# Reordering the stretch between the last images and the expert pairs: VectorE's queue for images 13 to 15 and the first expert lists, and TensorE's counts

## The chip, the cores and the metric

One core of a Trainium2 chip runs the whole program. The metric is the device time of one execution in microseconds (us), the median of the runs. The engines named below are TensorE (PE in the profile; PEld is its weight load), VectorE (DVE), ScalarE (ACT), GpSimd (POOL) and SyncE (SP, which here only issues DMAs). Each engine works through its own instruction queue in order; semaphores order the engines against each other.

## The reference, cut to what matters

Sixteen images are turned into patch tokens, joined with text tokens (325 rows of 192 per image, 5,200 rows in all), put through one linear attention with a decay mask, and then through a mixture of experts with a shared expert:

```python
h = concat(tokens(x), txt)
h = h + attn(layernorm(h))
x = layernorm(h)
sig = sigmoid(x @ Wg.T)                      # 128 experts
topk_idx = top_k(sig + e_bias, 6)            # 6 experts for each token
w = 2.5 * sig[topk_idx] / sum(sig[topk_idx])
# each expert takes its first 192 tokens: gather, gate/up, silu * up, down, times w, scatter-add
routed = sum over experts
shared = (silu(x @ Wsg) * (x @ Wsu)) @ Wsd   # hidden width 928
out = h + routed + shared
```

## The kernel before, in words

The program has three stages. **Images**: one step per image, image n + 1's attention beside image n's routing. **The stretch between**: the end of images 13 to 15, the first three chunks of rows of the shared expert (208, 384 and 384 rows; AHEAD), and the lists of the first experts. **Pairs**: a loop over pairs of active experts, each with one more chunk of the shared expert; one last chunk and the end follow. Every product in float32 is made of products of a high part (rounded by ScalarE) and a low part (the difference, by VectorE), so for each operand TensorE waits first for ScalarE and then for VectorE.

The order in each engine's queue is written out by hand, in one block for each engine; nothing plans it. The change touches only the stretch between, in the blocks of TensorE (from L1402) and of VectorE (from L1886). `last` is image 15. The pieces that matter:

- `turn` (L1157) transposes the normalised rows of an image with TensorE. For the second norm (n2) it writes bank 4, and waits until ScalarE has read the counts of an earlier image out of that bank. `split_turned` (L1549) makes the low part of the attention input on VectorE, `query` (L1173) uses it; `query_lo_A`, `query_lo_B` (L1602, L1606) make the low parts of the query for `score` (L1195).
- `residual`, `residual_stats`, `aggr` (L1588, L1598, L1541) add the attention to the rows and make the statistics of the second norm; GpSimd makes the reciprocal root from them, ScalarE the normalised rows (`normed`).
- `choices`, `best_of`, `chosen_of` (L1617, L1624, L1638): the biased scores, the six best of each token and the mask of chosen experts. `choose` is the three in a row. `running_counts` (L1224, TensorE) counts the chosen tokens of each expert along the image, `counts` (L867, ScalarE) reads that, `count_full` (L1668, VectorE) uses the total.
- For chunk o, piece m of eight: `s_up` (L1340, TensorE: gate and up product), `s_silu` (ScalarE), `s_mul` (L1850, VectorE: gate times up), `s_hi_part` (ScalarE), `s_lo_part` (L1862, VectorE), then `s_down` (L1358, TensorE) for each tile of rows, whose first tile waits piece by piece for the low parts; `s_half` (ScalarE) and `s_sum` (VectorE) take the result out of its bank.
- After the last count VectorE ranks the active experts and writes their `order`. SP then loads, in queue order, the counts of experts 0 and 1, image 15's weights to memory, the gate/up weights and the down weights of experts 0 and 1.
- The list of expert n: `slot_images` (L1779, VectorE), `count_rows` (L1289, TensorE), `slots` (L1789, VectorE, twice: half h of the mask), `slot_tokens` (L1795, VectorE). GpSimd's `get_tokens` (L743) waits for it, copies the indices and issues two gathers (L754); `turn_rows` (L1297, TensorE) transposes what they bring, between the second and the third piece of chunk 2.
- `load_first`, `load_more` (L485, L489) load a register from a table in SBUF; each engine's sequencer does its own.

The wait of the turn that the prediction follows:

```python
wait(pe, sig_ready, n)
wait(pe, ct_ready, n if counted is None else counted)   # counts of image n - 1 are read
```

Of the kernel before, what the change touches and what calls it, by code (L numbers as in the profile page):

```python
# [59 lines left out]
AHEAD = ((0, 208, 2), (208, WIDTH, 3), (208 + WIDTH, WIDTH, 3))  # L60
BASE = 208 + 2 * WIDTH
ALONE = 1
# [50 lines left out]
def build(nc, xp, txt, wtok, wgu, wdn, wsg, wsu, wsd, w_first, c_base, c_late,  # L113
# [5 lines left out]
    with ExitStack() as ctx:  # L119
# [382 lines left out]
        with nc.Block() as block:  # L502
# [622 lines left out]
            def _(pe):  # L1125
# [59 lines left out]
                def value(n):  # L1185
                    wait(pe, h1_ready, n)
                    for t in range(3):
                        r, o = TL[t], t * 128
                        data = (n1["hiA"][:, o:o + r], n1["loA"][:, o:o + r], n1["st"][:, o:o + r])
                        ps = pv_ps[0:r, t * D:(t + 1) * D] if t < 2 else pv2_ps[0:r, 0:D]  # L1190
                        mm = split_product(ps, data, [qv_hi[:, h, MC:MC + D] for h in range(2)],
                                           [qv_lo[:, h, MC:MC + D] for h in range(2)])
                    mm.then_inc(v_mm, 1)

                def score(n):  # L1195
                    pe.wait_ge(q_lo_ready, 2 * n + 2)
                    passes = ((n1["hiA"], qA_hi), (n1["hiA"], qA_lo), (n1["loA"], qA_hi), (n1["st"], qB_hi), (n1["st"], qB_lo))
                    for t in range(3):
                        r, o = TL[t], t * 128
                        for i, (x, q) in enumerate(passes):  # L1200
                            mm = pe.matmul(sc_ps[t][0:r, :], x[:, o:o + r], q[:, o:SP], start=i == 0, stop=i == 4)  # L1201
                        mm.then_inc(sc_mm, 1)
# [21 lines left out]
                def running_counts(n):  # L1224

                    pe.wait_ge(chosen_ready, n + 1)
                    for t in range(3):
                        o = t * 128
                        mm = pe.matmul(count_bank(n)[:, o:SP], chosen[0:TL[t], t, :], cum[0:TL[t], t, o:SP], start=t == 0, stop=t == 2)
                    mm.then_inc(ct_mm, 1)  # L1230
# [58 lines left out]
                def count_rows(j, n, h):  # L1289

                    wait(pe, le_ready, 4 * j + 2 * n + h)
                    if h == 0:
                        pe.wait_ge(image_ready, 2 * j + n + 1)
                    pe.matmul(cnt_ps[0:CH, 0:SP], image[:, h * CH:(h + 1) * CH], counts[n % 2][:, :],
                              start=True, stop=True).then_inc(cnt_mm, 1)
# [62 lines left out]
                def s_down(o, width, tiles, t, alone=False, parts=range(SM), bank_free=None):  # L1358
                    r = width // tiles
                    rows = slice(t * r, (t + 1) * r)  # L1360

                    if t != 1 and (alone != END or t == 0):
                        wait(pe, s_rows_ready, tiles_before(o) + max(t - 1, 0))
                    if bank_free is not None:
                        wait_apart(pe, passed, bank_free)
                    bank = down_bank(t, alone)
                    for m in parts:
                        if m == FM:
                            break
                        if t == 0:  # L1370
                            pe.wait_ge(s_lo_ready, SM * o + m + 1)
                        pe.matmul(bank[0:r, 0:2 * D], s_in_hi[:, m, rows], s_dn[:, m, :], start=m == 0, stop=False)  # L1372
                        pe.matmul(bank[0:r, 0:D], s_in_lo[:, m, rows], s_dn[:, m, 0:D], start=False, stop=False)  # L1373
                    if FM not in parts:
                        return
                    if t == 0:
                        pe.wait_ge(s_lo_ready, SM * o + SM)
                        pe.wait_ge(s_end_ready, o + 1)
                    mm = pe.matmul(bank[0:r, 0:D], s_last[:, rows], s_dl[:, :], start=False, stop=alone != END)
                    if alone != END:  # L1380
                        mm.then_inc(sd_mm, 1)
# [27 lines left out]
                s_up(0, data, width, 0, PACKED, PACKED_FREE[0])  # L1409
                query(last)  # L1410
                value(last)
                running_counts(last - 2)
                score(last)
                turn(n2, last - 1)
                attend(last)
                logits(last - 1)
# [12 lines left out]
                s_up(1, data_1, AHEAD[1][1], 0, ALONE, 3)  # L1429
                pe.wait_ge(s_inter_ready, 5)  # L1430
                s_down(0, width, tiles, 0, PACKED, range(4))
                running_counts(last)
                s_up(1, data_1, AHEAD[1][1], 1, ALONE, 7)
                s_down(0, width, tiles, 0, PACKED, range(4, SM))
                pe.wait_ge(set_dve, 1)
                pe.wait_ge(keep_in, 64)
# [32 lines left out]
                s_up(2, data, width, 5, ALONE)  # L1469
                count_rows(0, 2, 0)  # L1470
                s_up(2, data, width, 6, ALONE)
                count_rows(0, 2, 1)
                more_k = load_more(pe, act_n)
                s_up(2, data, width, 7, ALONE)
                for t in range(tiles):
                    s_down(2, width, tiles, t, ALONE)
# [44 lines left out]
            def _(dve):  # L1521
# [364 lines left out]
                last = B - 1  # L1886
                _, width, tiles = AHEAD[0]
                residual(last - 1)
                residual_stats(last - 1)
                aggr(n2, last - 1)  # L1890
                split_turned(last)
                choose(last - 2)
                query_lo_A(last)
                query_lo_B(last)
                decay(last)
                count_full(last - 2)
                chosen_weights(last - 2)
# [17 lines left out]
                s_mul(0, width, 4, PACKED)  # L1915
                weight_sums(last - 1)
                count_full(last - 1)
                choices(last)
                best_of(last)
                chosen_of(last)  # L1920
                s_lo_part(0, width, 3)
                s_mul(0, width, 5, PACKED)
                s_lo_part(0, width, 4)
                s_mul(0, width, 6, PACKED)
                s_lo_part(0, width, 5)
                s_mul(0, width, 7, PACKED)
                s_lo_part(0, width, 6)
# [41 lines left out]
                slots(0, 0, 0)  # L1969
                s_mul(1, width, 6, ALONE)  # L1970
                s_lo_part(1, width, 5)
                slots(0, 0, 1)
                slot_tokens(0, 0)
                s_mul(1, width, 7, ALONE)
                s_lo_part(1, width, 6)
                s_lo_part(1, width, 7)
                gu_low(0, 0, 0)
                s_sum(1, width, tiles, 0, ALONE)
                gu_low(0, 0, 1)
# [10 lines left out]
                for m in range(2, SM):  # L1990
                    s_mul(2, width, m, ALONE)
                    s_lo_part(2, width, m - 1)
                    if m == 2:
                        slots(0, 1, 0)
                    if m == 3:
                        slots(0, 1, 1)
                        slot_images(0, 2)
                        slot_tokens(0, 1)
                    if m in (5, 6):
                        slots(0, 2, m - 5)  # L2000
                s_lo_part(2, width, SM - 1)
                slot_tokens(0, 2)
                first_k = load_first(dve, act_n)
                for t in range(tiles):
# [163 lines left out]
```

## Time and profile before

| | us |
|---|---|
| median of 3 runs | 655.39 |
| the runs | 654.05, 655.39, 657.38 |
| the profiled execution | 654.27 |
| its span, first to last instruction | 652.4 |

| engine | busy us | share of the span |
|---|---|---|
| PE (matmul) | 639.1 | 98% |
| PEld (weight load) | 618.1 | 95% |
| DVE | 505.6 | 77% |
| ACT | 377.5 | 58% |
| POOL | 223.6 | 34% |

The images end at about 240 us from the start of the span, the pair loop begins at about 292. In a timeline each line gives the start, the duration, the engine, the line of the kernel, the operation and its operands (result<-sources), and in brackets the time for which the engine stood idle before it and the instruction whose end released it. Durations of neighbours on one engine overlap by their pipelines: the time to the next start is what one costs. A matmul's listed end is modelled, so a busy TensorE can still be waiting for a short time. The row "DMA to landing" of a view of one line gives the least, the median and the most time from issue to arrival of the DMAs issued in the window.

### The profile page before, as it was taken

How to read it: one execution, taken by the hardware profiler on the slowest of the kernel's cores; microseconds unless marked ns; L12 is line 12 of the kernel's file. 1: busy time of each engine (PE TensorE's matmuls, PEld its weight loads, DVE VectorE, ACT ScalarE, POOL GpSimd, SP SyncE). 2: the span in 40 equal slices, each digit the busy share in tenths (PEclk: the TensorE clock that was granted, in tenths of full speed). 3: DMA queues.
4: the chain of work that ended last, by engine and by line, in shares of the span. 5: the costliest groups of instructions: out<-in, count | busy, mean ns of one | idle time of the engine just before them, and what ended most of it. 6: DMA issues, size and time to landing. Idle time of an engine off the chain costs nothing.

```text
span 652.4 us, 17464 instructions
## 1 busy us (share of the span) xinstructions
PE 639.1 (98%) x4877; PEld 618.1 (95%) x4878; DVE 505.6 (77%) x1553; ACT 377.5 (58%) x893; POOL 223.6 (34%) x326
## 2 busy tenths in 40 slices
PE   7999999999999999999999999999999999999997
PEld 7999999999999888889999999999999999999997
DVE  2568888888888888767878787878787878787863
ACT  1467676767766676535555555646464646464643
POOL 3233323333243210220343434343434343434340
PEclk9999999999999999999999999999999999999999
DMA  8356444555543333613454454545363635454452
GB/s 238 119 175 191 150 151 146 150 163 167 160 137 120 98 109 80 145 41 79 105 121 108 108 120 94 132 94 128 81 130 78 142 79 130 98 113 115 107 121 54
DMA packets 75044, 79.54 MB, mean 122 GB/s; under 512 B 6489, under 2 KB 66793, under 8 KB 75018
## 3 DMA queue, kind: packets, MB, share of 16 engines
q1 hardware_dynamic: 61498, 64.55, 33.4%
q0 software_dynamic: 11760, 12.31, 12.6%
q10 hardware_dynamic: 1760, 2.39, 1.2%
q8 instruction: 10, 0.16, 0.1%
q14 instruction: 16, 0.13, 0.1%
HBM read 51.91 MB, written 19.32 MB: 109 GB/s over the span
## 4 chain that ended last, share of the span: by engine, by line
PE 87%; DVE 5%; DMA 3%; issue 2%; ACT 1%; POOL 1%; ACTq 0%; DVEq 0%; POOLq 0%; SPq 0%
PE bank L1355 24%; PE bank L1320 12%; PE bank L1372 7%; PE bank L1131 6%; PE bank L1152 5%; PE bank L1212 4%; PE bank L1201 4%; PE bank L1373 3%; PE bank L1182 3%; PE bank L1334 2%; PE bank L1335 2%; PE bank L1336 2%; PE bank L1167 1%; PE bank L1170 1%; DMA base<-c_base 1%
## 5 line engine op out<-in xcount | busy, mean ns | idle before, releaser
L1859 DVE TENSOR_TENSOR s_inter<-s_gate,bank 128x384 f32<-128x384 f32 (+1 forms) x112 | 60.2, 539 | 43.4 <-PE bank L1355 35.0
L1372 PE MATMUL bank<-s_dn,s_in_hi 128*128 128x384 f32 (+1 forms) x287 | 87.6, 367 | 1.0 <-DVE s_in_lo L1867 1.0
L968 ACT ACTIVATE s_gate<-bank 128x384 f32<-128x384 f32 (+1 forms) x112 | 53.3, 477 | 58.1 <-PE bank L1355 58.1
L764 POOL DMA_INDIRECT result<-y_rows,put_idx x40 | 66.5, 1662 | 54.9 <-DVE y_rows L1846 39.3
L1355 PE MATMUL bank<-all_hiA,s_hi 128*128 (+4 forms) x210 | 73.8, 351 | 1.4 <-DVE s_inter L1859 1.3
L1373 PE MATMUL bank<-s_dn,s_in_lo 128*128 128x192 f32 (+1 forms) x287 | 72.1, 251 | 0.0
L1355 PE MATMUL bank<-all_B,s_hi 128*128 (+4 forms) x210 | 70.2, 334 | 0.0
L1355 PE MATMUL bank<-all_B,s_lo 128*128 (+4 forms) x210 | 70.2, 334 | 0.0
L1355 PE MATMUL bank<-all_loA,s_hi 128*128 (+4 forms) x210 | 70.0, 333 | 0.0
L1355 PE MATMUL bank<-all_hiA,s_lo 128*128 (+4 forms) x210 | 69.8, 332 | 0.0
L960 ACT ACTIVATE gate<-bank 116x192 f32<-116x192 f32 x80 | 26.5, 331 | 66.7 <-PE bank L1320 66.4
L1372 PEld LDWEIGHTS bank<-s_dn,s_in_hi 128*128 128x128 f32 (+1 forms) x287 | 53.8, 187 | 2.2 <-DVE s_in_lo L1867 1.8
L1373 PEld LDWEIGHTS bank<-s_dn,s_in_lo 128*128 128x128 f32 (+1 forms) x287 | 54.5, 190 | 0.0
L754 POOL DMA_INDIRECT x_rows<-yw_rows,get_idx x46 | 44.1, 959 | 27.3 <-POOL get_idx L750 20.3
L1867 DVE TENSOR_TENSOR s_in_lo<-s_inter,s_in_hi 128x384 fp32r<-128x384 f32 (+1 forms) x98 | 52.6, 537 | 0.7 <-ACT s_in_hi L976 0.6
L836 ACT ACTIVATE y<-h,shift,rstd 128x192 f32<-128x192 f32 (+4 forms) x96 | 45.5, 538 | 11.4 <-POOL shift L684 11.2
L976 ACT ACTIVATE s_in_hi<-s_inter 128x384 fp32r<-128x384 f32 (+1 forms) x98 | 49.5, 505 | 2.9 <-DVE s_inter L1859 2.9
L1822 DVE TENSOR_TENSOR gu_lo<-raw_gu,gu_hi 128x928 fp32r<-128x928 f32 x42 | 46.9, 1117 | 1.0 <-ACT gu_hi L942 1.0
L1334 PE MATMUL bank<-down_hi,inter_hi 116*96 116x192 f32 x160 | 42.5, 266 | 0.0
L1320 PE MATMUL bank<-x_st,gu_lo 128*116 128x192 f32 x160 | 42.4, 265 | 0.0
L1320 PE MATMUL bank<-x_loA,gu_hi 128*116 128x192 f32 x160 | 42.4, 265 | 0.0
L1320 PE MATMUL bank<-x_hiA,gu_lo 128*116 128x192 f32 x160 | 42.3, 264 | 0.0
(242 smaller groups left out, 2116.7 us busy)
## 6 DMA issues: line engine op xcount, KB each, us to landing
raw_gu<-wgu SPq DMA_DIRECT2D x22, 464.0 KB, 3.7
raw_gu<-wgu SPq DMA_DIRECT2D x44, 232.0 KB, 4.9
patches<-xp SPq DMA_DIRECT2D x14, 588.0 KB, 4.4
down_w<-wdn SPq DMA_DIRECT2D x22, 348.0 KB
result<-s_rows POOLq DMA_DIRECT2D x12, 288.0 KB, 7.0
result<-h SPq DMA_DIRECT2D x16, 192.0 KB
yw_rows<-y SPq DMA_DIRECT2D x16, 192.0 KB
all_hiA<-y_hiA SPq DMA_DIRECT2D x16, 162.5 KB, 2.6
```

The costliest lines, as they stand in the source:

```text
L764: pool.indirect_dma_start(acc[:, :], bass.IndirectOffsetOnAxis(ap=put_idx[:, h:h + 1], axis=0), y_rows[:, h, :], None, compute_op=ALU.add) ...
L836: ins = act.activation(c["y"][0:r, t, 0:cols], h[0:r, t, 0:cols], ACT.Identity, bias=c["shift"][0:r, t:t + 1], scale=c["rstd"][0:r, t:t + 1])
L968: act.activation(s_gate[m % 2][0:r, 0:width], up_banks(m, alone)[0][0:r, 0:width], ACT.Silu).then_inc(s_gate_ready, 1)
L976: act.activation(s_in_hi[:, m, 0:width], s_inter[m % 2][:, 0:width], ACT.Copy).then_inc(s_hi_ready, 1)
L1320: mm = pe.matmul(ps, w, x[:, :], start=i == 0, stop=i == 4)
L1334: pe.matmul(ps, inter_hi[:, m, rows], w_hi[:, m, :], start=m == 0, stop=False)
L1355: mm = pe.matmul(ps[0:r, 0:width], w, x, start=i == 0, stop=i == 4)
L1372: pe.matmul(bank[0:r, 0:2 * D], s_in_hi[:, m, rows], s_dn[:, m, :], start=m == 0, stop=False)
L1373: pe.matmul(bank[0:r, 0:D], s_in_lo[:, m, rows], s_dn[:, m, 0:D], start=False, stop=False)
L1822: dve.tensor_tensor(gu_lo[n % 2][:, h, :], raw_gu[n % 2][:, h, :], gu_hi[n % 2][:, h, :].bitcast(F32), ALU.subtract).then_inc(gu_split, 1)
L1859: dve.tensor_tensor(s_inter[m % 2][0:r, 0:width], s_gate[m % 2][0:r, 0:width], up, ALU.mult).then_inc(s_inter_ready, 1)
L1867: dve.tensor_tensor(lo_part, s_inter[m % 2][0:r, 0:width], hi_part.bitcast(F32), ALU.subtract).then_inc(s_lo_ready, 1)
```

## The change

Only the order of calls in two queues changes; no instruction is added or removed. On TensorE: `running_counts` of image 13 goes behind `score` of image 15; `running_counts` of image 15 goes behind the second piece of chunk 1; the register load `load_more` goes ahead of the second half count of expert 2. On VectorE: `split_turned` of image 15 goes ahead of image 14's statistics; the two query rests of image 15 go ahead of `best_of` and `chosen_of` of image 13; the low part 3 of chunk 0 goes ahead of image 15's `choices` and `best_of`, and its `chosen_of` behind the product of piece 6; expert 0's second mask and slot list go behind chunk 1's last low part; expert 1's slot list goes one piece later; expert 2's second mask goes behind chunk 2's last low part.

```diff
--- before.py
+++ after.py
@@ -1409,8 +1409,8 @@
                 s_up(0, data, width, 0, PACKED, PACKED_FREE[0])
                 query(last)
                 value(last)
+                score(last)
                 running_counts(last - 2)
-                score(last)
                 turn(n2, last - 1)
                 attend(last)
                 logits(last - 1)
@@ -1429,8 +1429,8 @@
                 s_up(1, data_1, AHEAD[1][1], 0, ALONE, 3)
                 pe.wait_ge(s_inter_ready, 5)
                 s_down(0, width, tiles, 0, PACKED, range(4))
+                s_up(1, data_1, AHEAD[1][1], 1, ALONE, 7)
                 running_counts(last)
-                s_up(1, data_1, AHEAD[1][1], 1, ALONE, 7)
                 s_down(0, width, tiles, 0, PACKED, range(4, SM))
                 pe.wait_ge(set_dve, 1)
                 pe.wait_ge(keep_in, 64)
@@ -1469,8 +1469,8 @@
                 s_up(2, data, width, 5, ALONE)
                 count_rows(0, 2, 0)
                 s_up(2, data, width, 6, ALONE)
+                more_k = load_more(pe, act_n)
                 count_rows(0, 2, 1)
-                more_k = load_more(pe, act_n)
                 s_up(2, data, width, 7, ALONE)
                 for t in range(tiles):
                     s_down(2, width, tiles, t, ALONE)
@@ -1886,12 +1886,14 @@
                 last = B - 1
                 _, width, tiles = AHEAD[0]
                 residual(last - 1)
+                split_turned(last)
                 residual_stats(last - 1)
                 aggr(n2, last - 1)
-                split_turned(last)
-                choose(last - 2)
+                choices(last - 2)
                 query_lo_A(last)
                 query_lo_B(last)
+                best_of(last - 2)
+                chosen_of(last - 2)
                 decay(last)
                 count_full(last - 2)
                 chosen_weights(last - 2)
@@ -1915,13 +1917,13 @@
                 s_mul(0, width, 4, PACKED)
                 weight_sums(last - 1)
                 count_full(last - 1)
+                s_lo_part(0, width, 3)
                 choices(last)
                 best_of(last)
-                chosen_of(last)
-                s_lo_part(0, width, 3)
                 s_mul(0, width, 5, PACKED)
                 s_lo_part(0, width, 4)
                 s_mul(0, width, 6, PACKED)
+                chosen_of(last)
                 s_lo_part(0, width, 5)
                 s_mul(0, width, 7, PACKED)
                 s_lo_part(0, width, 6)
@@ -1969,11 +1971,11 @@
                 slots(0, 0, 0)
                 s_mul(1, width, 6, ALONE)
                 s_lo_part(1, width, 5)
-                slots(0, 0, 1)
-                slot_tokens(0, 0)
                 s_mul(1, width, 7, ALONE)
                 s_lo_part(1, width, 6)
                 s_lo_part(1, width, 7)
+                slots(0, 0, 1)
+                slot_tokens(0, 0)
                 gu_low(0, 0, 0)
                 s_sum(1, width, tiles, 0, ALONE)
                 gu_low(0, 0, 1)
@@ -1995,10 +1997,12 @@
                     if m == 3:
                         slots(0, 1, 1)
                         slot_images(0, 2)
+                    if m == 4:
                         slot_tokens(0, 1)
-                    if m in (5, 6):
-                        slots(0, 2, m - 5)
+                    if m == 5:
+                        slots(0, 2, 0)
                 s_lo_part(2, width, SM - 1)
+                slots(0, 2, 1)
                 slot_tokens(0, 2)
                 first_k = load_first(dve, act_n)
                 for t in range(tiles):
```

## Rows read from the trace of the kernel before

**Rows 1.** The page's first part, TensorE: busy us, share, instructions; then its weight load.

```profile
PE 639.1 (98%) x4877; PEld 618.1 (95%) x4878; DVE 505.6 (77%) x1553; ACT 377.5 (58%) x893; POOL 223.6 (34%) x326
```

**Rows 2.** Windows: length, busy us of PE, PEld, DVE, ACT, POOL, then clock, DMA share, GB/s.

```profile
218.00:226.50 8.50, 7.03 (x59) 6.29 (x56) 6.61 (x27) 5.07 (x14) 1.75 (x4) 1.00 0.29 92
240.00:252.00 12.00, 11.16 (x77) 9.96 (x76) 9.97 (x42) 7.48 (x22) 0.00 (x0) 1.00 0.20 67
270.00:281.00 11.00, 11.00 (x68) 10.82 (x67) 8.26 (x25) 6.22 (x15) 1.45 (x1) 1.00 0.37 69
281.00:289.00 8.00, 7.04 (x40) 5.69 (x39) 6.02 (x17) 3.80 (x9) 2.10 (x3) 1.00 0.13 35
```

**Rows 3.** TensorE's timeline, 220 to 274: start us, us, engine, line, operation.

```profile
220.17 0.41 PE L1182 MATMUL bank<-y_hiA,qv_hi 128*128 128x326 f32 x1 [0.64 <-DVE y_loA L1551]
...
224.01 0.43 PE L1229 MATMUL bank<-cum,chosen 128*128 128x326 bf16 x3 [0.46 <-DVE chosen L1642]
224.81 0.42 PE L1201 MATMUL bank<-qA_hi,y_hiA 128*128 128x326 f32 x1 [0.37 <-DVE qB_lo L1608]
...
226.49 0.33 PE L1167 MATMUL bank<-ident,y 128*128 128x128 f32 x1
...
245.72 0.42 PE L1355 MATMUL bank<-all_hiA,s_hi 128*128 128x384 f32 x1 [0.61 <-DVE s_inter L1859]
...
248.50 0.34 PE L1379 MATMUL bank<-s_dl,s_last 96*104 96x192 f32 x1
...
264.68 0.45 PE L1372 MATMUL bank<-s_dn,s_in_hi 128*128 128x384 f32 x1 [0.76 <-DVE s_in_lo L1867]
...
273.62 0.25 PE L1301 MATMUL bank<-ident,x_rows 96*128 96x96 f32 x1
```

**Rows 4.** ScalarE's timeline, 218 to 271.

```profile
218.42 0.44 ACT L818 ACTIVATE y_hiA<-bank 128x325 fp32r<-128x325 f32 x1
...
224.86 0.51 ACT L873 ACTIVATE countT<-bank,room 128x326 bf16<-128x326 f32 x1
225.27 0.25 ACT L875 ACTIVATE room<-bank,room 128x1 f32<-128x1 f32 x1
...
246.26 0.53 ACT L873 ACTIVATE countT<-bank,room 128x326 bf16<-128x326 f32 x1
...
270.86 0.85 ACT L946 ACTIVATE down_hi<-down_w 116x768 fp32r<-116x768 f32 x1 [3.50 <-DMA down_w<-wdn]
```

**Rows 5.** VectorE's timeline, 223 to 274.

```profile
223.87 0.49 DVE L1604 TENSOR_TENSOR qA_lo<-bank,qA_hi 128x326 fp32r<-128x326 f32 x1
224.28 0.48 DVE L1608 TENSOR_TENSOR qB_lo<-bank,qB_hi 64x326 fp32r<-64x326 f32 x1
...
247.57 0.42 DVE L1671 SCALAR_TENSOR_TENSOR images_full<-late,room,images_full 128x192 f32<-128x192 f32 x1 [0.27 <-issue]
...
252.79 0.27 DVE L1953 CAST order<-bank 1x128 int32<-1x128 f32 x1
...
263.43 0.16 DVE L1805 TENSOR_TENSOR slot_tok<-tok,past 96x2 int32<-96x2 f32 x1
...
273.14 0.54 DVE L1859 TENSOR_TENSOR s_inter<-s_gate,bank 128x384 f32<-128x384 f32 x1
```

**Rows 6.** GpSimd's timeline: the second gather of expert 0.

```profile
266.59 1.64 POOL L754 DMA_INDIRECT x_rows<-yw_rows,get_idx  x1 [0.30 <-issue]
```

**Rows 7.** Line L754, window 262 to 274: the two gathers of expert 0.

```profile
DMA to landing us min/median/max: 4.6/5.5/6.4
```

**Rows 8.** Line L754, window 240 to 300: six gathers, of experts 0 to 2.

```profile
DMA to landing us min/median/max: 2.7/3.0/6.4
```

**Rows 9.** Line L619, window 240 to 300: SP's five loads of counts.

```profile
DMA to landing us min/median/max: 1.6/2.2/8.3
```

**Rows 10.** Timeline of TensorE's weight load, at 284.67.

```profile
284.67 0.13 PEld L1355 LDWEIGHTS bank<-all_hiA,s_hi 128*64 128x64 f32 x1 [0.87 <-issue]
```

**Rows 11.** The table of registers' values: TensorE's loads, 277 to 285 (first and last start at the end).

```profile
L487 PEldq TENSOR_LOAD <-tables x1: 315/315/315, 277.8 to 277.8; - x1
L490 PEldq TENSOR_LOAD <-tables x1: 304/304/304, 283.8 to 283.8; - x1
```

## The prediction

> **What bounds the kernel now.** I read the busy shares first: TensorE is busy 639.1 us, 98% of the span [rows 1]. The kernel runs at TensorE's pace, so a change that only reorders work pays only where TensorE stands still. Next I read the windows over the stretch that the diff touches [rows 2]: TensorE is busy 7.03 of 8.50 us at 218 to 226.5, 11.16 of 12.00 at 240 to 252, 7.04 of 8.00 at 281 to 289, and all of the time at 270 to 281. That is 1.47 + 0.84 + 0.96 us lost. Third comes TensorE's timeline [rows 3], where the bracket gives the idle time and what ended it: it names VectorE each time, and adds 0.76 us at 264.68. So 4.03 us is all that the touched places lose, 0.6% of the run. The granted clock is 1.00 in these windows, so there is no clock to win back. What remains is to follow each moved item through the in-order queues. I count in us from the span's start.
>
> **Part 1, image 15's split and query rests first; counts of image 13 behind the scores.** Three waits can go: 0.64 us of the query for VectorE's split, 0.46 of the counts for the chosen mask, 0.37 of the scores for the second query rest [rows 3]. The split no longer stands behind the statistics; it starts when ScalarE's high part is there, at 218.42 + 0.44 = 218.86 [rows 4]. The query then starts at about 219.45 instead of 220.17, and both rests are done at about 222.7, so the scores can run from 222.8 to 224.5 (they took 226.49 - 224.81 = 1.68). But on VectorE the chosen mask now comes last. It ended just before 224.0 [rows 3]. To that come 0.5 of waiting for the high part and 0.9 for the two rests (0.41 to the next start, and 0.48) [rows 5], less some 0.25 of waits of VectorE on itself between choices, best and mask that the rests now fill: 225.1.
>
> The turn of image 14 on TensorE (226.49) waits for ScalarE's counts of image 13, because it writes the bank that they read. Before, 1.68 us of scores lay between the counts and that turn. Now nothing does: counts 0.43 [rows 3], ScalarE's pair 225.27 + 0.25 - 224.86 = 0.66 [rows 4], and some 0.05 for each of three semaphores, so the turn starts at 225.1 + 1.25 = 226.35 to 226.45. The three waits go and two others (for the mask, for ScalarE) take their place. I take a gain of 0.1, with bounds of a gain of 0.5 (mask 0.4 earlier) and a loss of 0.3. Image 14's statistics end 1.5 later, so its normalised rows are ready near 225.2; the wait above covers that. SP's stores of those counts and rows go out up to 0.9 later and nothing in this stretch reads them; if the cover is gone, the same 0.9 at most is at stake.
>
> **Part 2, low part 3 ahead of the last choice; counts of image 15 behind a whole product.** The product at 245.72 waits for VectorE's seventh gate product [rows 3]. That no longer stands behind the chosen mask (0.43 + 0.28, less overlap), so the product starts 0.7 earlier, at 245.0. The counts of image 15 follow it, and it takes about 1.84: they run at 246.9 instead of ahead of 245.72. ScalarE's counts then start at about 247.35 instead of 246.26 [rows 4]. Behind them on ScalarE are the last high part, a gate, image 14's weights and the first half sum, all 1.1 later. VectorE's full-count instruction waits for them: about 248.2 instead of 247.57 [rows 5], with the last low part queued behind it. TensorE's closing piece of the first down group came 248.50 - 247.57 = 0.93 after that instruction [rows 3, 5]; now that gives 249.15, a loss of 0.65. With part 1 TensorE is 0.55 late. Bounds: 0 (if the wait is hidden) to 1.1 (ScalarE's whole shift).
>
> The list of active experts follows on VectorE behind that half sum: its order was written at 252.79 [rows 5], now some 0.7 later. SP's loads of expert 0 and 1 wait for it. The down weights arrived at 270.86, after ScalarE had waited 3.50 for them [rows 4]; at 271.5 they hold both ScalarE's and VectorE's queues, so the gate product of 273.14 [rows 5] ends at 273.14 + 0.54 + 0.7 = 274.4, and TensorE's product behind the turn of the gathered rows, until now about 0.27 after 273.62 [rows 3], cannot start before that: 0.5 late at least.
>
> **Part 3, expert 0's second mask and slot list behind the last pieces.** TensorE's wait of 0.76 at 264.68 [rows 3] goes, since the gate product no longer stands behind 1.3 us of list work. The list, though, was written at 263.43 + 0.16 [rows 5]. Behind the last low part it starts near 264.4 in the old timing and ends at 265.7; with the 0.55 it is some 2.7 late. GpSimd's two gathers wait for it; the second was issued at 266.59 [rows 6] and is now issued near 269.3. The two took 4.6 and 6.4 us to land [rows 7], while expert 0's and 1's down weights were still arriving; the second landed at 273.0, only 0.6 before TensorE's turn of the rows at 273.62 [rows 3]. With the same 6.4 it lands at 275.7. TensorE, which would arrive at about 273.5, waits there with its whole queue behind it: 2.05 late against before.
>
> The bounds of the landing are 2.7 and 6.4, the least and most of the six gathers up to 300 [rows 8]. At 2.7 the rows are there at 272.0 and only the 0.5 of the down weights remains. I take 6.4, since the down weights, delayed by the same order, still arrive then. The Trainium skill, DMA: Bandwidth & Descriptors, section "Queues, rings and completion order", speaks for a shorter time: each DMA engine takes turns between queues after a packet, at most 64 descriptors; by that the gather would wait for a turn and not for the weights, and the sum would be that of the first rival. The 6.4 of the second gather, 3.7 over the least, does not look like one short turn.
>
> **Part 4, lists of experts 1 and 2, register load ahead.** TensorE's weight load idles 0.87 at 284.67, with no releaser [rows 10]: there a register load at 283.8 [rows 11] follows a wait for VectorE's mask, so nothing queued covers it. A load of the same kind at 277.8 [rows 11] lies in a window in which TensorE never stops [rows 2]. Moved ahead of the wait, it runs under the product before. With the slot list of expert 1 one product later, the small wait before that product goes too. I take a gain of 1.05, bounds 0.5 to 1.2. The later lists of experts 1 and 2 are first needed in the pair loop, over 10 us on; that covers them.
>
> **Sum.** 2.05 late at the turn of the rows (parts 1 to 3 together) - 1.05 = 1.0 us slower. The profiled execution took 654.27, so 655.3 by its own time. The runs shown have a median of 655.39 and reach from 654.05 to 657.38; the middle of all four executions is 654.83, and I predict 655.8. Half a per cent, 3.3 us, is about what a measurement of this kernel can tell from no change.
>
> **Rivals.** (a) The gathers land fast. For it: the least of 2.7 [rows 8]. Against: their own 4.6 and 6.4 [rows 7]. Then 0.5 - 1.05 = 0.55 gained: 654.3. (b) The count chain costs nothing as well, because VectorE and ScalarE find the time that I charge. Then the order is 0.1 earlier, the product after the turn is 0.25 earlier, and 1.3 is gained: 653.5. For it: ScalarE is busy only 7.48 of 12.00 there [rows 2]; against: the three items stand in one in-order queue. All 4.03 back would be 650.8, but the part 1 waits come back elsewhere by the code's own wait. (c) Slower: the gather queues wholly behind the down weights. One load of counts in this stretch took 8.3 to land, against a median of 2.2 [rows 9]. With 8.3 the rows land at 277.6, 4.0 late, 2.95 lost: 657.8; from 8.7 on the loss is over 3.3 us. Against: the gather is on another queue. (d) The change does nothing, since what it moves is hidden either way: 654.8; against it are the brackets of rows 3.
>
> **How the numbers follow.** Forecast 0.48, (a) 0.26, (b) 0.12, (c) 0.07, (d) 0.03; 0.04 is left for more than (b) gives. All but that last case and the end of (c) lie within 3.3 us: faster 0.04, same 0.90, slower 0.06. The range goes from just below (b) to just above (c): 653.0 to 658.0, which also takes in the bounds of part 2 and the spread of the runs.
>
> **What would show it.** After: no wait at the query of image 15; TensorE idle before the counts of image 13 and again before the turn of image 14, which starts at 226.4; full count at 248.2 and the closing piece near 249.1; no wait near 264; the second gather issued near 269.3; TensorE idle some 2 us before the turn of expert 0's rows; no hole of the weight load at the register load. A turn of the rows before 274.5 refutes the forecast; one after 278 makes it case (c).

## The result, and the profile after

| | before | after |
|---|---|---|
| median of 20 runs, us | 655.52 | 657.62 |
| lowest and highest | 654.05, 658.57 | 656.02, 662.13 |
| the profiled execution | 654.27 | 660.52 |
| its span, mean granted clock | 652.4, 0.997 | 658.9, 0.992 |

The ratio after to before is 1.0039, 95% interval 1.0025 to 1.0053: slower by 2.6 us (1.6 to 3.5); the two medians alone differ by 2.10. The forecast was no change that can be told, by a sum of +1.0. The median lies in the range given, but the change is a measurable loss, over twice the sum.

The two profiled executions differ by 6.25 us, and the start-up accounts for 1.88 of that before the first touched instruction. Chunk 0's first product, which the change does not touch, starts at 218.19 in the profile of before and at 220.07 in that of after; over all 14 kernels profiled here it starts between 217.45 and 220.85. So I count from that product, here called the **mark**. A **stand** is a stretch in which TensorE waits with its whole queue behind it. TensorE's timeline of the changed kernel, with the rows that answer to [rows 3]:

```profile
220.07 0.34 PE L1355 MATMUL bank<-all_hiA,s_hi 128*128 128x208 f32 x1
...
221.33 0.41 PE L1182 MATMUL bank<-y_hiA,qv_hi 128*128 128x326 f32 x1
...
227.07 0.43 PE L1229 MATMUL bank<-cum,chosen 128*128 128x326 bf16 x3 [0.57 <-DVE chosen L1642]
228.37 0.67 PE L1167 MATMUL bank<-ident,y 128*128 128x128 f32 x3 [0.86 <-ACT room L875]
...
229.38 2.93 PE L1212 MATMUL bank<-v_sb,scores 128*128 128x192 f32 x9
...
238.98 0.50 PE L1167 MATMUL bank<-ident,y 128*128 128x128 f32 x3 [0.30 <-ACT y L836]
...
250.13 0.43 PE L1229 MATMUL bank<-cum,chosen 128*128 128x326 bf16 x3
...
252.85 0.34 PE L1379 MATMUL bank<-s_dl,s_last 96*104 96x192 f32 x1 [1.44 <-DVE s_last L1867]
...
279.70 0.42 PE L1301 MATMUL bank<-ident,x_rows 96*128 96x96 f32 x1 [2.27 <-DMA x_rows<-yw_rows,get_idx]
```

The waits that the prediction wanted gone are gone: none at the query, and the 0.76 of before at 264.68 is gone. The wait for VectorE's gate product at chunk 1's second piece, 0.61 before [rows 3], is still 0.53. Three new stands have come: 0.57 + 0.86 around the counts of image 13, 1.44 ahead of the closing piece of the first down group, 2.27 ahead of the turn of expert 0's rows. The windows of the same kernel (length, busy us of PE, PEld, DVE, ACT, POOL, then granted clock, DMA share, GB/s) show what the prediction did not price:

```profile
226.50:228.51 2.01, 0.57 (x4) 0.38 (x5) 1.33 (x6) 1.73 (x6) 0.00 (x0) 1.00 0.00 0
228.51:231.92 3.41, 3.41 (x14) 3.17 (x14) 2.38 (x11) 0.81 (x3) 0.00 (x0) 0.50 0.30 98
...
276.00:279.70 3.70, 1.43 (x9) 1.10 (x7) 3.03 (x8) 1.32 (x3) 1.45 (x1) 1.00 0.24 72
279.70:283.10 3.40, 3.40 (x13) 3.40 (x14) 0.87 (x3) 1.34 (x4) 0.00 (x0) 0.50 0.71 86
283.10:289.00 5.90, 5.90 (x37) 5.73 (x35) 4.82 (x15) 2.62 (x7) 0.00 (x0) 1.00 0.01 3
```

The granted clock is the third number from the end. TensorE was idle for most of the first row, and then ran at 0.50, that is 1.2 instead of 2.4 GHz, in the second; the same again around the turn at 279.70. In those rows TensorE is fully busy, so busy time alone hides the loss. The same stretch of the kernel before, in the same view, and the turn of image 15 in its timeline:

```profile
226.49:229.90 3.41, 3.41 (x28) 3.07 (x26) 3.13 (x14) 1.11 (x4) 0.00 (x0) 1.00 0.30 96
```

```profile
235.59 0.50 PE L1167 MATMUL bank<-ident,y 128*128 128x128 f32 x3 [0.28 <-ACT y L836]
```

Twice as many matrix products (28 for 14) fit into 3.41 us there. From the turn of image 14 to that of image 15 TensorE took 10.61 us (228.37 to 238.98) against 9.10 before (226.49 to 235.59): 1.51 lost with the same instructions.

The lateness behind 1.44 and 2.27 is read on the other engines. ScalarE, then VectorE, then GpSimd of the changed kernel, the rows that answer to [rows 4], [rows 5] and [rows 6]:

```profile
250.60 0.53 ACT L873 ACTIVATE countT<-bank,room 128x326 bf16<-128x326 f32 x1 [1.66 <-PE bank L1229]
251.03 0.25 ACT L875 ACTIVATE room<-bank,room 128x1 f32<-128x1 f32 x1
...
274.64 0.85 ACT L946 ACTIVATE down_hi<-down_w 116x768 fp32r<-116x768 f32 x1 [3.55 <-DMA down_w<-wdn]
```

```profile
251.91 0.42 DVE L1671 SCALAR_TENSOR_TENSOR images_full<-late,room,images_full 128x192 f32<-128x192 f32 x1 [1.50 <-ACT room L875]
...
252.43 0.37 DVE L1867 TENSOR_TENSOR s_last<-s_inter,s_last 32x208 fp32r<-32x208 f32 x1
...
270.01 0.16 DVE L1805 TENSOR_TENSOR slot_tok<-tok,past 96x2 int32<-96x2 f32 x1
```

```profile
272.24 1.21 POOL L754 DMA_INDIRECT x_rows<-yw_rows,get_idx  x1 [0.99 <-POOL get_idx L750]
273.76 0.93 POOL L754 DMA_INDIRECT x_rows<-yw_rows,get_idx  x1 [0.30 <-issue]
```

The landing row of these two gathers (line L754, window 262 to 276.5) answers to [rows 7]:

```profile
DMA to landing us min/median/max: 4.0/4.9/5.9
```

VectorE waits 1.50 for ScalarE's counts, with the last low part queued behind that; the list of expert 0 comes at 270.01, the second gather goes out at 273.76 and needs 5.9, so the rows are there at 279.66, and the turn starts at 279.70.

### The profile page after: what moved, and what is told of

Read it like the earlier page. It is cut to its first block, busy times and chain, and to the rows that moved or that the text cites. A ratio compares the mean times of both kernels' runs of the same rounds, so it can differ in the third digit from the quotient of the medians.

```text
span 658.9 us, 17464 instructions
## 1 busy us (share of the span) xinstructions
PE 641.6 (97%) x4877; PEld 621.1 (94%) x4878; DVE 505.8 (77%) x1553; ACT 377.6 (57%) x893; POOL 224.2 (34%) x326
## 4 chain that ended last, share of the span: by engine, by line
PE 84%; DMA 4%; DVE 4%; issue 3%; ACT 2%; POOL 1%; SPq 0%; DVEq 0%; POOLq 0%; ACTq 0%
PE bank L1355 23%; PE bank L1320 12%; PE bank L1372 7%; PE bank L1131 6%; PE bank L1212 5%; PE bank L1152 5%; PE bank L1201 4%; PE bank L1182 3%; PE bank L1373 3%; PE bank L1334 2%; PE bank L1335 2%; PE bank L1336 2%; DMA h<-txt 2%; PE bank L1167 2%; PE bank L1170 1%
## 5 line engine op out<-in xcount | busy, mean ns | idle before, releaser
L1372 PEld LDWEIGHTS bank<-s_dn,s_in_hi 128*128 128x128 f32 (+1 forms) x287 | 53.7, 187 | 1.0 <-DVE s_in_lo L1867 0.5
L754 POOL DMA_INDIRECT x_rows<-yw_rows,get_idx x46 | 43.5, 946 | 27.3 <-POOL get_idx L750 20.3
```

## The experiments

All times are medians; each ratio is to the kernel before, run on the same chip in the same rounds. A time is compared with the changed kernel's 657.62 only loosely, as that was measured in other rounds. The table gives, for each profiled execution, the start of five pieces of TensorE's work in us after the mark, read from its timeline: the turn of image 14, the turn of image 15, the closing piece of chunk 0's first down group (L1379), the turn of expert 0's rows (L1301), and the closing piece of chunk 2's first down group (L1379). The last column counts the stretches at half clock between the mark and that last piece.

| kernel | turn 14 | turn 15 | closing 0 | rows | closing 2 | at 0.50 |
|---|---|---|---|---|---|---|
| before | 8.30 | 17.40 | 30.31 | 55.43 | 69.91 | 0 |
| after | 8.30 | 18.91 | 32.78 | 59.63 | 74.32 | 2 |
| part1 | 8.31 | 18.93 | 31.83 | 56.94 | 71.68 | 1 |
| part2 | 8.29 | 17.39 | 31.28 | 57.94 | 72.27 | 1 |
| part3 | 8.31 | 17.41 | 30.31 | 57.38 | 71.79 | 0 |
| part4 | 8.30 | 17.40 | 30.31 | 55.41 | 69.30 | 0 |
| no3 | 8.30 | 17.19 | 31.05 | 56.17 | 69.27 | 0 |
| fill | 8.80 | 17.84 | 31.69 | 60.11 | 73.27 | 1 |
| late_down | 8.31 | 18.92 | 32.80 | 57.22 | 70.72 | 1 |
| best | 8.31 | 17.41 | 30.32 | 54.79 | 69.64 | 0 |
| all_sp | 8.31 | 17.38 | 31.25 | 56.55 | 69.71 | 0 |
| p34 | 8.30 | 17.40 | 30.31 | 57.58 | 71.12 | 0 |
| p4_sp | 8.30 | 17.40 | 30.31 | 55.57 | 68.74 | 0 |
| best2 | 8.30 | 17.40 | 30.32 | 55.38 | 68.61 | 0 |

Behind the last piece the two kernels hardly differ: from it to the end of the span are 364.3 us before and 364.5 after.

**Each part alone.** The four parts, each the only edit of the kernel before; their diffs are the change's own.

> The kernel before with part 1 alone (image 15's split and rests first, counts of image 13 behind the scores). Theory (stalls that let the clock fall): TensorE's turn of image 14 starts at the same time as before, within 0.2 us once the start-up is taken off, so 0 in runs in which the clock stays; in others the granted clock halves for 3.4 us just after that turn and 1.5 us are lost; median 0 to +1.5. Rival (the count chain of part 2 is the whole loss): 0. Rival (part 1 takes waits away for good): -0.7 to -1.4.

Measured: 655.52, ratio 1.0001 (0.9983 to 1.002). In its profile the turn of image 14 stands where it stood, 8.31, and then the clock halves:

```profile
229.16:229.86 0.70, 0.70 (x7) 0.70 (x8) 0.57 (x4) 0.00 (x0) 0.00 (x0) 1.00 0.00 0
229.86:233.27 3.41, 3.41 (x13) 2.94 (x13) 1.81 (x10) 1.75 (x5) 0.00 (x0) 0.50 0.37 125
```

The turn of image 15 is 1.53 later than before, as in the whole change. The timed runs as a whole do not show that loss, so it does not come in every run. By the time alone the rival with 0 fits as well; the other, waits gone for good, falls by the two new waits of 0.57 and 0.87 in this profile.

> The kernel before with part 2 alone (low part 3 ahead of the last choice, counts of image 15 behind a whole product). Theory: the closing piece of the first down group is 0.95 late and the order of the list as well; nothing gives it back, so +0.95, or +2.4 where the clock falls in the 1.4 us stand. Rival (count chain is the whole loss of the change): +2 or more in runs of full clock too. Rival (ScalarE and VectorE find the time): 0.

Measured: 656.65, ratio 1.0014 (0.9991 to 1.0038): inconclusive by its time, between the theory and the rival with 0. In its profile VectorE waits 1.52 for ScalarE's counts and TensorE 1.44 at the closing piece, which is 0.97 later than before. Behind it the clock halves too (251.03 to 254.45), and the way from there to the turn of the rows takes 26.66 instead of 25.12, 1.54 more.

> The kernel before with part 3 alone (expert 0's second mask and list behind the last pieces). Theory: no wait near 264, the second gather issued 2.2 to 2.8 later, TensorE stands about 2 us ahead of expert 0's turn of rows and is 1.5 to 2 late behind it; the clock then falls in most runs and costs 1.3 more: +1.5 to +3.3. Rival (count chain): 0 or a gain of 0.6. Rival (gathers land in 2.7): -0.2.

Measured: 657.96, ratio 1.0033 (1.0014 to 1.0053): alone, this part loses nearly what the whole change loses (1.0039), though the two intervals overlap. Its TensorE timeline:

```profile
266.98 0.45 PE L1372 MATMUL bank<-s_dn,s_in_hi 128*128 128x384 f32 x1 [0.17 <-DVE s_rows L1874]
275.33 0.30 PE L1301 MATMUL bank<-ident,x_rows 96*128 96x96 f32 x1 [2.45 <-DMA x_rows<-yw_rows,get_idx]
```

The wait of 0.76 [rows 3] is gone; the 0.17 is a later one, for VectorE's sum of an earlier tile. 2.45 stand at the turn, which is 1.95 late. No half clock follows here, so the 1.88 that are left at the last piece are the wait alone.

> The kernel before with part 4 alone (lists of experts 1 and 2 later, the register load ahead of the count). Theory: the weight load's idle 0.87 us at the register load goes, and with it the small wait before it: -1.1 to -1.25. Rival (the load only moves its cost to the next product): 0.

Measured: 654.26, ratio 0.9986 (0.9964 to 1.0008): by its time a gain is likely but not shown. The hole at the register load [rows 10] is gone. From the turn of the rows to the last piece TensorE takes 13.89 instead of 14.48, although this execution has a wait of 0.54 for VectorE's gate product, behind late down weights; without that 13.35, a gain of 1.1. The later lists and the earlier register load were not tried apart.

**The change without part 3.** VectorE's two calls go back to their place:

```diff
                 s_lo_part(1, width, 5)
+                slots(0, 0, 1)
+                slot_tokens(0, 0)
                 s_mul(1, width, 7, ALONE)
...
-                slots(0, 0, 1)
-                slot_tokens(0, 0)
```

> The change with part 3 undone: expert 0's second mask and slot list are ahead of the last pieces again; parts 1, 2 and 4 stay. Theory (the late list is the main loss): the turn of expert 0's rows finds its rows there, no wait over 0.5 us before it, the 0.76 us wait at the second-last piece is back; time = the changed kernel less about 2.5 us, so 655.2, 0 to 0.5 under or over the kernel before (part 2 costs 1.0, part 4 gives 1.1). Rival (the delayed count chain of part 2 carries the loss, because it delays order and down weights): the turn of the rows is still over 1.5 us late, time 656.8 or more, 1.5 over the kernel before.

Measured: 655.45, ratio 1.0004 (0.9983 to 1.0025): the theory's time, with 0.77 of wait back where before had 0.76 [rows 3], and a turn of the rows 0.74 late against before, half of what the rival asked for. So part 3 carries most of the loss. This run also shows the stands of part 1 (0.58 and 0.87) with no half clock behind them, and the turn of image 15 is then 0.21 earlier than before. That is not a fixed gain: all_sp, with the same stands and full clock, has 0.02.

**Filling the stands.** Products that nothing reads, in three places of the changed kernel:

```diff
+                fill(psum[3], sig_ready, last - 1, 6)
                 running_counts(last - 2)
+                fill(psum[3], None, 0, 6)
                 turn(n2, last - 1)
...
+                fill(psum[2], None, 0, 14)
                 turn_rows(0, 0)
```

> The change, plus products whose results nothing reads: 6 ahead of the counts of image 13, 6 ahead of the turn of image 14 and 14 ahead of the turn of expert 0's rows, so that TensorE works through the three stands. Theory (a stand of TensorE is followed by 3.4 us at half the granted clock, as after 228.4 and 279.7 in the changed kernel's trace, and this costs about 1.4 us each time on top of the wait): the waits for data stay as long as they were, but the granted clock stays at 1.00 from 228 to 240 and from 279 to 289, and the time is 0.7 to 2.5 us under the changed kernel (655.1 to 656.9). Rival (the clock falls there for another reason than the stand): the halvings stay and the time is that of the changed kernel or a little over it (657.6 to 658.2).

Measured: 658.63, ratio 1.0045 (1.002 to 1.007): the time is what the rival said. The profile is not. The clock stays at 1.00 in both filled stretches and falls behind the one stand that was left open, that of 1.43 at the closing piece:

```profile
226.00:240.00 14.00, 13.27 (x109) 12.32 (x107) 10.85 (x47) 9.92 (x29) 1.72 (x4) 1.00 0.28 91
251.89:255.30 3.41, 3.41 (x16) 3.06 (x15) 1.81 (x10) 0.00 (x0) 0.00 (x0) 0.50 0.19 54
276.00:290.00 14.00, 14.00 (x84) 13.43 (x83) 11.15 (x32) 6.18 (x15) 3.10 (x4) 1.00 0.26 41
```

The filling overshoots as well: the turn of image 14 is 0.50 late. One half clock for two, and the rows of expert 0 come no earlier; in the profile that is 73.27 for 74.32, and in the timed runs no gain at all. As a remedy it failed, and the theory's time was wrong. As a test of the cause it is one execution, and the same stands unfilled keep the clock in some executions too.

**Which weights the gather meets.** One line moves in SP's queue of the changed kernel:

```diff
                 load_down(0, 0, True)
-                load_down(0, 1, True)
                 act_n = load_active(sp)
...
                 load_counts(0, 3)
+                load_down(0, 1, True)
```

> The change, with one edit in SP's queue: the down weights of expert 1 are issued behind the counts of expert 3 instead of behind the down weights of expert 0. Theory (the two gathers of expert 0's rows share their DMA engines with the down weights, and expert 1's come first): the second gather lands in 3 to 4 us after its issue instead of 5.9, the wait of 2.3 us ahead of the turn of the rows shrinks to under 0.8, and the time is 1.0 to 2.5 us under the changed kernel (655.1 to 656.6). Rival (the gather is slow by itself, by its many small rows, whatever else arrives): it lands in 5 to 6.5 us as before, the wait stays over 1.8, the time stays within 0.5 us of the changed kernel.

Measured: 656.63, ratio 1.0011 (0.9993 to 1.0028). By the time this is 1.0 under the change, at the very edge of the theory's range, and the two intervals still touch; the trace is clearer. The landing row of the two gathers in the same view, against 4.0/4.9/5.9 above, and the turn:

```profile
DMA to landing us min/median/max: 2.7/2.9/3.1
```

```profile
276.22 0.25 PE L1301 MATMUL bank<-ident,x_rows 96*128 96x96 f32 x1
```

The second gather is issued 53.7 after the mark in both kernels and lands in 3.1, nearly half, with the same list and the same rows; the wait at the turn is gone, and the turn is 2.41 earlier than in the change. The rival, a gather slow by itself, falls: expert 1's down weights, on another queue, cost the gather 2.8 us. The Trainium skill, DMA: Bandwidth & Descriptors, section "Queues, rings and completion order", has each DMA engine take turns between queues packet by packet. The 2.8 us show that the gather's share of these turns was not one short wait; how many turns it took no view here shows.

**The whole change with SP's queue put in another order**, and four variants on the kernel before. In all_sp, p4_sp and best2 SP issues expert 0's down weights ahead of expert 1's gate/up weights; p34 leaves SP's queue as it was, and best has the edit of late_down:

```diff
                 load_weights(0, 0, True)
-                load_weights(0, 1, True)
                 load_down(0, 0, True)
-                load_down(0, 1, True)
+                load_weights(0, 1, True)
...
                 load_counts(0, 3)
+                load_down(0, 1, True)
```

> The whole change with another order in SP's queue: the down weights of expert 0 are issued ahead of expert 1's gate/up weights, and expert 1's down weights behind the counts of expert 3. Theory (the rows of expert 0 are late because list, gather and weights share their way; the rest is parts 1 and 2): the wait ahead of the turn of the rows is under 0.5 us, ScalarE's wait for the down weights of 3.55 shrinks by 1 or more, the turn comes 57.0 us or earlier after the start of chunk 0's first piece (59.6 in the changed kernel), and the time is 655.0 to 656.5, still over the kernel before by the stands of parts 1 and 2 and the halvings of the clock behind them. Rival (the down weights are late whatever their place, by the load on the DMA engines): the turn comes later than 58.5 and the time is 657 or more.

Measured: 655.26, ratio 0.9986 (0.9968 to 1.0003), whose interval lies wholly below the change's 1.0025 to 1.0053. The turn comes 56.55 after the mark, with 0.71 of wait:

```profile
274.90 0.30 PE L1301 MATMUL bank<-ident,x_rows 96*128 96x96 f32 x1 [0.71 <-DMA x_rows<-yw_rows,get_idx]
```

The turn is as early as the theory said, and the time is in its range, though not over the kernel before. Its other numbers missed: the wait was to be under 0.5, and ScalarE's wait for the down weights did not shrink (3.69). A new order of loads in another queue takes back the loss of the change. What that order is worth without parts 3 and 4 was not tried.

> The kernel before with parts 3 and 4 alone, SP's queue unchanged. Theory (part 3 loses 1.9 us by the gather behind the down weights, part 4 wins 1.1 to 1.4): a wait of 1.5 to 2.5 us ahead of the turn of the rows, time 655.4 to 656.8. Rival (parts 3 and 4 are good together by themselves, and the order of SP's queue plays no role): time 653.0 to 654.2, no wait over 0.5 us at the turn.

Measured: 657.13, ratio 1.0028 (1.0008 to 1.0048), with 2.49 of wait at the turn; the time is 0.3 over the theory's range:

```profile
276.72 0.30 PE L1301 MATMUL bank<-ident,x_rows 96*128 96x96 f32 x1 [2.49 <-DMA x_rows<-yw_rows,get_idx]
```

Parts 3 and 4 together lose, with SP's queue as it was.

> The kernel before with three edits alone: part 3 (late list of expert 0), part 4 (register load ahead, later lists of experts 1 and 2), and the down weights of expert 1 issued behind the counts of expert 3. Parts 1 and 2 are left out. Theory (part 3 alone lost only by the gather behind the down weights, and saves the 0.76 us wait; part 4 saves about 1.1): the turn of the rows waits under 0.5 us, no hole at the register load, time 1.0 to 1.9 us under the kernel before (653.5 to 654.4). Rival (the late list costs by its own lateness, whatever the weights do): the turn waits 1.5 us or more and the time is 655.4 to 657.

Measured: 653.25, ratio 0.9966 (0.9948 to 0.9984), faster by 2.2 us, a little more than the theory said. It is p34 with that edit: one moved line in SP's queue turns the loss into a gain, and the second gather lands in 4.0 instead of 6.1. The profiled execution shows no wait at the turn, but one of 1.51 behind it:

```profile
275.57 0.41 PE L1355 MATMUL bank<-all_hiA,s_hi 128*128 128x384 f32 x1 [1.51 <-DVE s_inter L1859]
```

> The kernel before with part 4 alone and the new order in SP's queue (expert 0's down weights ahead of expert 1's gate/up weights, expert 1's down weights last). Theory (with expert 0's list early, the weights' order matters little for the rows; the wait of 0.76 us stays): time 653.7 to 654.6, the turn of the rows without a wait, no wait for the down weights at the product behind it. Rival (the early list and the late weights are better still): 652.5 to 653.5.

Measured: 654.28, ratio 0.9969 (0.9952 to 0.9987); the turn without a wait, and none behind it, as the theory had it.

> The kernel before with parts 3 and 4 and the new order in SP's queue (expert 0's down weights ahead of expert 1's gate/up weights, expert 1's down weights last). Theory (after the order with only expert 1's down weights moved, a wait of 1.5 us for expert 0's down weights was left behind the turn of the rows; issued 2.5 us earlier they no longer hold ScalarE's and VectorE's queues): that wait is under 0.3 us, and the time is 652.0 to 653.3, under the kernel before by 2 to 3. Rival (the earlier down weights meet the gathers and hold them): a wait of 1 us or more at the turn of the rows, time 653.8 or more.

Measured: 654.00, ratio 0.9977 (0.9961 to 0.9992). The 1.51 are gone as the theory said, but 0.47 of wait is left at the turn and the time is 0.7 above its bound; the rival's time fits (653.8 or more), its 1 us of wait does not. The last three intervals overlap: all three beat the kernel before and the change, and which of them is best these runs don't settle. Since p4_sp does without part 3, the late list of expert 0 brings nothing that can be measured once the weights are out of the way.

## Why the prediction was wrong

**The step that failed** is the one sentence "there is no clock to win back". It looked at the granted clock of the kernel before as something that could only be won; it was something to lose. The prediction said correctly that waits removed would come back as others, and priced each new stand by its length alone. In the profiled run two of them were followed by a stretch at 0.50. The first cost 1.51 (above). For the second, 14.69 from the turn of the rows to the last piece stand against 13.16 in all_sp and in fill, which have the same products there and no half clock: 1.53. The trace's sum is then 74.32 - 69.91 = 4.41 late, and 4.41 - 1.51 - 1.53 = 1.37 without the clock, against the forecast's 1.0. The chains were thus right in this execution, their sum was low by 0.4, and a second price was left out.

How often that price is paid varies from run to run. Of the 20 timed runs of the change, two have a mean granted clock of 1.00 and spans of 654.5 and 654.7; four have 0.992, the profiled one's, and spans of 658.9 to 660.1. Seven runs at 1.00 of the kernel before, in the rounds of no3, have a median span of 652.8. By these few runs the waits alone are worth some 1.8, and the rest of the 2.6, 0.8, is what the half clocks add on average. The mean of the runs' clocks gives more: 0.9952 in the change and 0.9977 in the kernel before (rounds of no3) is 1.6 us of full clock lost over 655, about one stretch of 3.41 at half more per run, so an estimate of 1.4 to 1.5. The clock's part of the 2.6 is thus known only as 0.8 to 1.5, and the waits' as 1.1 to 1.8.

That the half clocks are caused by the stands rests on place, on the filled stands and on counts. In the 14 profiles there are six half clocks between the mark and the last piece, each begins at most 1.7 us after the end of one of the three new stands, and there is none in the five kernels that have none of these stands (before, part4, best, p4_sp, best2; best has its 1.51 at another place, without one). The same stand does not always bring one: three times of five with part 1's edit unfilled, twice of six at the closing piece, once of three at 2.2 us or more ahead of the turn. The timed runs show the longest stand as the worst. A mean clock of 0.995 or less meant a half clock in this stretch in four of the five profiles that have it (in best2 it was a longer one at the start). Such a mean stands in 28 of 44 runs of the three kernels with a stand of 2.2 us or more (after, part3, p34). It stands in 13 of 60 runs of the five with shorter stands alone (part1, part2, no3, late_down, all_sp; none of the 12 of all_sp), in 4 of 45 of part4, best, p4_sp and best2, in 7 of 99 of the kernel before, and in 4 of 8 of fill. What decides in a single run was not tried. The Trainium skill, TensorE: Matmul & The Clock Gate, section "HAM oscillation — how this bites in real kernels", describes a kernel in which TensorE's wait for a DMA throttles the clock, so that the products behind it start slow. The row at 279.70 (0.50 behind a wait of 2.27 for a DMA) agrees. The row at 228.51 shows the same behind waits for VectorE and ScalarE, and part3, with 2.45 for a DMA, shows such a wait without it.

The prediction also took 3.3 us as about what a measurement can tell from no change, and gave "same" 0.90 on that ground. The 20 runs tell the ratio to within 0.9 us, so even its own +1.0 was just outside what they leave open. By its own sign the turn, 277.8 once the start-up is taken off, lies just under the 278 of rival (c); without the 1.51 it would be 276.3.

**Part 1** had its waits right: query 1.26 after the mark as forecast, the two waits in the places named, and the turn of image 14 at 8.30, not moved (a gain of 0.1 was forecast). With the clock held, image 15's turn gains 0.21 (no3) or 0.02 (all_sp).

**Part 2** had the right chain, count, ScalarE, full count, last low part, closing piece; its size was low. Forecast 0.65, measured 0.97 alone. In the change, 32.78 - 30.31 - 1.51 = 0.96. The short step is the one from ScalarE's counts to the full count: the prediction allowed 0.85 (247.35 to 248.2), the change takes 1.31 (250.60 to 251.91), and so did the kernel before (246.26 to 247.57) in the prediction's own [rows 4] and [rows 5]. The stand was not foreseen as 1.44 in one piece.

**Part 3** had the right mechanism as well. TensorE's wait at the turn was forecast as some 2 and is 2.27. The list was later than forecast (gather 3.8 late against 2.7, after taking off the 1.51), and the landing 5.9 for 6.4; that these two errors, and a TensorE that arrives later itself, leave the wait so near its forecast is partly luck. From the closing piece to the turn the change loses 26.85 - 25.12 = 1.73. Rival (a), fast gathers, is what late_down makes true: 3.1, and the wait goes. The argument against it, that the gather's time is not one short turn, held.

**Part 4** gains about what was forecast, 1.05: from the turn of the rows to the last piece 14.48 before, and with part 4 and full clock 13.10 (no3) to 13.54 (p34), so 0.9 to 1.4; only part4 itself and best have less, with their waits of 0.54 and 1.51 in that stretch. Rivals (b) and (d) are refuted by the stands; (c) by the 5.9.

## What to carry to other kernels

A stand of TensorE costs its length and, in some runs, the clock behind it: when a reorder puts a longer wait in the place of short ones, price the clock too, and look at the granted clock behind it rather than at busy time. Before a list that a gather waits for is put off, look at what other queues will be loading when the gather goes out; here the order of bulk loads in SP's queue decided whether the same reorder (parts 3 and 4) lost 1.8 us or won 2.2. And where many small gains are bundled, try each alone: one part of four gained in its trace here, and one lost nearly as much as the whole.

## What was not expected of the hardware

Waits of 0.57 and 0.86, 1.3 us apart from start to start, in an otherwise busy TensorE were followed by a stretch at half clock in three executions and by none in two, at a cost of 1.5 us each. A gather of one expert's rows took 5.9 us beside another expert's down weights and 3.1 without them.
